# Cross-attention of a two-layer decoder: 64-row tiles for two groups, keys by 128, maxima in two-bank pairs, values three chunks at a time

### Which function is being tuned?

```python
def _L0_xattn_ref(query, key, value, Wq, Wk, Wv, Wo):
    rep = NUM_HEADS // NUM_KV_HEADS                     # 32 // 8
    q = (query @ Wq).reshape(b, sq, NUM_HEADS, HEAD_DIM).transpose(0, 2, 1, 3)
    k = (key @ Wk).reshape(b, sk, NUM_KV_HEADS, HEAD_DIM).transpose(0, 2, 1, 3)
    v = (value @ Wv).reshape(b, sk, NUM_KV_HEADS, HEAD_DIM).transpose(0, 2, 1, 3)
    k = jnp.repeat(k, rep, axis=1)
    v = jnp.repeat(v, rep, axis=1)
    scores = jnp.einsum('bhqd,bhkd->bhqk', q, k) * HEAD_DIM ** (-0.5)
    probs = jax.nn.softmax(scores, axis=-1)
    out = jnp.einsum('bhqk,bhkd->bhqd', probs, v)
    return out.transpose(0, 2, 1, 3).reshape(b, sq, DIM) @ Wo
```

### Which lines change?

Chunks of keys are 128 (the last 92) and no longer 125, in the context projection of the values too. In layer 0, two groups no longer share a contraction of 98 rows with zero blocks: one lies in partitions 0 to 49 and one in 64 to 113, so each matmul contracts 50 rows in one half of the array. In layer 1, tiles of maxima are 112 queries and never cross a group, and in layer 0 a tile that crosses a group is first computed whole for one group and then in part for the next. A unit of maxima fills two PSUM banks and one VectorE reduction takes both; there are two such pairs instead of three single banks. The transposes of maxima and outputs take turns in the same pairs, and one bank instead of two accumulates the output. The product with the values runs for three chunks at a time, and twelve exponential buffers replace six. The load of the values moves to the start of the window before.

```diff
-CH, NCH = 125, 12
+CH, NCH = 128, 12
+ROWS = [min(CH, SK - CH * k) for k in range(NCH)]
...
-                        mm = pe.matmul(self.vps[m % self.NB][0:CH, 0:256], c[:, k, m * CH:(m + 1) * CH],
+                        mm = pe.matmul(self.vps[m % self.NB][0:ROWS[m], 0:256], c[:, k, m * CH:m * CH + ROWS[m]],
...
-        GS = 1 if masked else 2
-        NS, SW = G // GS, GS * QG
-        TR = GS * HD
-        ZR = 3 * TR + (S if masked else 0)
+        NP_ = 1 if masked else 2
+        NS = G // NP_
+        ZR = 3 * HD + (S if masked else 0)
         KR = ZR + 2
+        SPAN = KR if masked else 64 + KR
+        MT = 2 * G if masked else 7
+        MP = 112 if masked else 128
+        NM = MT * PT // 2 if masked else MT * PT
...
-        PR, SR, MR = 6, 3, 3
+        PR, SR, MR = 2 * BU, 3, 2
...
-        mps = [a.ps(f"mps{n}") for n in range(MR)]
-
-        ops, TC = [a.ps(f"ops{h}") for h in range(2)], 256
+        mps = [a.ps(f"mps{n}", (128, 2, 512)) for n in range(MR)]
+        ops = a.ps("ops")
...
+        X, Y = 6, 19
+        BASE = NM + 1
+
+        def place(m):
+            return m + (m >= 6) + (m >= 18)
...
-            def maximum_unit(wb, m0, ib, ub, m):
-                if not (isinstance(wb, int) and wb == 0 and m < MR):
-                    pe.wait_ge(m_red, m0 + m + 1 - MR)
-                for row, rows, stack, c in pieces(t):
-                    mm = pe.matmul(mps[m % MR][row:row + rows, 0:NP], qst[ub][0:ZR, h * NS // 2 + stack, c:c + rows],
-                                   kst[ub][0:ZR, h * NS // 2 + stack, part * NP:(part + 1) * NP], start=True, stop=True)
+            def maximum_unit(bank, taken, ib, ub, m):
+                ge(pe, m_free, taken + 1 - MR)
+                for half in range(2):
+                    if masked:
+                        t, part = (2 * m + half) // PT, (2 * m + half) % PT
+                        mm = pe.matmul(bank[0:MP, half, 0:NP], qst[ub][0:ZR, t * MP:(t + 1) * MP],
+                                       kst[ub][0:ZR, t // 2, part * NP:(part + 1) * NP], start=True, stop=True)
+                        continue
+                    rows, keys = slice(64 * half, 64 * half + ZR), slice(m % PT * NP, (m % PT + 1) * NP)
+                    stack, lo, hi = PIECES[m // PT][0]
+                    at = m // PT * 128
+                    mm = pe.matmul(bank[:, half, 0:NP], qst[ub][rows, at:at + 128], kst[ub][rows, stack, keys], start=True, stop=True)
+                if not masked:
+                    for stack, lo, hi in PIECES[m // PT][1:]:
+                        for half in range(2):
+                            rows, keys = slice(64 * half, 64 * half + ZR), slice(m % PT * NP, (m % PT + 1) * NP)
+                            mm = pe.matmul(bank[lo - at:hi - at, half, 0:NP], qst[ub][rows, lo:hi], kst[ub][rows, stack, keys],
+                                           start=True, stop=True)
                 mm.then_inc(m_ps, 1)
...
+            def extra(bank, taken, wb, hb, wo, ho):
+                ge(pe, m_free, taken + 1 - MR)
+                if wb is not None:
+                    pe.wait_ge(mneg_sb, 2 * wb + hb + 1)
+                    mm = pe.transpose(bank[0:MH[hb], 1, 0:MP], mneg[hb][:, :], ident[0:MP, 0:MP])
+                if wo is not None:
+                    pe.wait_ge(o_sb, 2 * wo + ho + 1)
+                    for jh in range(2):
+                        mm = pe.transpose(bank[0:112, 0, jh * 128:(jh + 1) * 128], osb[ho][:, jh * 112:(jh + 1) * 112], ident[:, :])
+                mm.then_inc(m_ps, 1)
+
+            def pv_block(w, p0, i, u, b):
+                h = b // 4
...
+                for k in range(BC * (b % 4), BC * (b % 4) + BC):
+                    chunk = NCH * h + k
+                    pe.wait_ge(p_sb, p0 + 2 * chunk + 2)
+                    for c in range(4):
+                        x, side = (c // 2, c % 2) if masked else (c % 2, c // 2)
+                        g = 4 * h + c
+                        mm = pe.matmul(ops[32 * c:32 * c + 32, 0:QG],
+                                       v[u][0:ROWS[k], (k * G + g) * VS:(k * G + g) * VS + 32],
+                                       p[0:ROWS[k], (2 * chunk + x) % PR, side * QG:(side + 1) * QG],
+                                       start=(k == 0), stop=(k == NCH - 1))
+                    mm.then_inc(pv, 1)
...
             def window(w, i, u, first, last):
...
+                for b in range(NB):
+                    h = b // 4
+                    for j in range(BU):
+                        n = BU * b + j
+                        k, x = n // 2 % NCH, n % 2
...
+                        for side in range(2):
+                            if masked:
+                                rows, stack = slice(0, KR), 4 * h + 2 * x + side
+                            else:
+                                rows, stack = slice(64 * x, 64 * x + KR), 2 * h + side
+                            mm = pe.matmul(sps[n % SR][0:ROWS[k], side * QG:(side + 1) * QG],
+                                           kst[u][rows, stack, k * CH:k * CH + ROWS[k]],
+                                           qst[u][rows, stack * QG:(stack + 1) * QG], start=True, stop=True)
                         mm.then_inc(s_ps, 1)
...
+                        if j in (0, 1, 4) and not last:
+                            m = 3 * b + (0, 1, 4).index(j)
+                            if m < NM:
+                                maximum_unit(ring(u, place(m)), r0 + place(m), i if u == 0 else i + 1, 1 - u, m)
+                        if j == 2:
+                            if b > 0:
+                                pv_block(w, p0, i, u, b - 1)
+                            elif not (first and u == 0):
+                                pv_block(w - 1, p0 - NU, i - (1 - u), 1 - u, NB - 1)
+                        if j == 5 and b == 1:
+                            more = not (first and u == 0)
+                            extra(ring(u, x_at), r0 + x_at, w, 1, w - 1 if more else None, 1)
+                        if j == 5 and b == 5:
+                            extra(ring(u, y_at), r0 + y_at, None if last else w + 1, 0, w, 0)
...
+            def maximum(bank, taken, wb, m):
+                dve.wait_ge(m_ps, taken + 1)
...
+                nc.vector.tensor_reduce(out, bank[0:MP, :, 0:NP], AX.X, ALU.max).then_inc(m_free, 1)
```

More of the change, by code:

```diff
@@ L1270, in cross_attention @@
         const = a.sb("const", [2, SK], F16)
+        pad = a.sb("pad", [1, 1])
         if masked:
@@ L1287, in cross_attention, with load_kq @@
         s_ps, p_sb, pv = a.sem("s_ps"), a.sem("p_sb"), a.sem("pv")
-        m_ps, m_red, mneg_sb, mT_ps, mhi_sb, mlo_sb = (a.sem(n) for n in ("m_ps", "m_red", "mneg_sb", "mT_ps", "mhi_sb", "mlo_sb"))
-        o_sb, oT_ps, rden_sb, att_sb = (a.sem(n) for n in ("o_sb", "oT_ps", "rden_sb", "att_sb"))
+        m_ps, m_free, mneg_sb, mhi_sb, mlo_sb = (a.sem(n) for n in ("m_ps", "m_free", "mneg_sb", "mhi_sb", "mlo_sb"))
+        o_sb, rden_sb, att_sb = (a.sem(n) for n in ("o_sb", "rden_sb", "att_sb"))
         att_out = [a.sem(f"att_out{h}") for h in range(2)]
         block = ctx.enter_context(nc.Block())
-        KQ_DMAS = 3 + 3 * GS
-        def load_kq(sp, n, i, u, h):
+        KQ_DMAS = 6 * NP_
+        def load_kq(sp, n, u, h):
             stacks = slice(h * NS // 2, (h + 1) * NS // 2)
[L1297 to L1305, removed]
+            cols = slice(h * NS // 2 * QG, (h + 1) * NS // 2 * QG)
+            for half in range(NP_):
+                for r, part in enumerate((0, 0, 1)):
+                    rows = slice(64 * half + HD * r, 64 * half + HD * r + HD)
+                    sp.dma_start(kst[u][rows, stacks, :],
+                                 scr["k"][n, part, layer].rearrange("(a e d) t -> e d a t", e=NP_, d=HD)[half, :, stacks, :]
+                                 ).then_inc(k_in[u][h], 16)
+                for r, part in enumerate((0, 1, 0)):
+                    rows = slice(64 * half + HD * r, 64 * half + HD * r + HD)
+                    sp.dma_start(qst[u][rows, cols].rearrange("p (a c) -> p a c", c=QG),
+                                 scr["q"][part, n].rearrange("(a e d) c -> e d a c", e=NP_, d=HD)[half, :, stacks, :]
                                  ).then_inc(k_in[u][h], 16)
@@ L1320, in windows, with extras @@
                 one(B - U + u, B // U - 1, u, False, u == U - 1)
+        PIECES = [sorted([(g, max(128 * t, QG * g), min(128 * t + 128, QG * g + QG))
+                          for g in range(128 * t // QG, (128 * t + 127) // QG + 1)], key=lambda x: x[1] - x[2]) for t in range(7)]
+        def extras(last):
+            return (0, 1) if last else (X, Y)
         @block.sync
@@ L1327, in _ @@
             for u in range(U):
-                if not masked:
-                    sp.wait_ge(cleared, u + 2)
                 for h in range(2):
-                    load_kq(sp, u, 0, u, h)
-                sp.wait_ge(cleared, 1)
```

(129 more changed lines are left out.)

87 lines of the change are left out of this document (45 added, 42 removed).

### What does the profiler show before the change?

One profiled execution on the slowest core, in us unless ns is written; L12 is line 12 of the kernel. 1 busy time (PEld: TensorE's weight loads), 2 busy tenths in 40 slices (PEclk: granted clock), 3 DMA queues, 4 the chain that ended last, 5 costly groups with the idle time before them and its releaser, 6 DMA issues. The chain is left out here.

```text
span 2823.5 us, 54216 instructions
## 1 busy us (share of the span) xinstructions
PE 2572.8 (91%) x19114; PEld 1427.0 (51%) x19114; DVE 1594.1 (56%) x2822; ACT 1220.5 (43%) x2396; POOL 115.9 (4%) x84
## 2 busy tenths in 40 slices
PE   7999999999969999999978899996699999999976
PEld 4666676676742333333335676764144444444443
DVE  4344254344428888888814545444577666766726
ACT  3343243343323666666641222222066555555641
POOL 1011001101100000000000000000000000000000
PEclk9999999999987999999989999998599999999987
DMA  6433343343322222222150000000623222322120
GB/s 229 146 138 117 122 155 120 133 146 120 100 88 70 63 61 63 64 64 64 56 178 28 15 22 18 14 11 15 109 44 65 54 44 55 53 54 52 38 79 26
DMA packets 127278, 218.24 MB, mean 77 GB/s; under 512 B 63758, under 2 KB 73726, under 8 KB 127152
## 3 DMA queue, kind: packets, MB, share of 16 engines
q1 hardware_dynamic: 127152, 216.67, 27.4%
HBM read 148.83 MB, written 64.31 MB: 75 GB/s over the span
## 5 line engine op out<-in xcount | busy, mean ns | idle before, releaser
L1527 DVE TENSOR_REDUCE xa_mxp<-xa_mps 128x1 f32<-128x500 f32 x1344 | 870.5, 674 | 323.8 <-PE xa_mps L1402 322.2
L1498 ACT ACTIVATE xa_p<-xa_sps 125x448 f32<-125x448 f32 x1536 | 772.4, 542 | 547.3 <-PE xa_sps L1454 518.4
L1402 PE MATMUL xa_mps<-xa_kst,xa_qst 96*128 96x500 f16 (+4 forms) x1920 | 601.2, 404 | 62.4 <-DMA xa_qst<-xa_qsel 35.7
L1454 PE MATMUL xa_sps<-xa_qst,xa_kst 106*125 106x224 f16 (+1 forms) x2304 | 585.9, 312 | 21.9 <-ACT xa_p L1498 17.2
L1435 PE MATMUL xa_ops<-xa_p,xa_v 125*32 125x224 f32 x6144 | 467.5, 369 | 0.7 <-ACT xa_p L1498 0.7
L1454 PEld LDWEIGHTS xa_sps<-xa_qst,xa_kst 106*125 106x125 f16 (+1 forms) x2304 | 276.4, 138 | 346.4 <-ACT xa_p L1498 228.6
L1402 PEld LDWEIGHTS xa_mps<-xa_kst,xa_qst 96*128 96x128 f16 (+4 forms) x1920 | 170.6, 108 | 222.5 <-issue 120.5
L312 DVE SCALAR_TENSOR_TENSOR kv_klo<-kv_kps,kv_khi 128x500 f16<-128x500 f32 x96 | 65.2, 679 | 335.4 <-ACT kv_khi L268 335.4
L1435 PEld LDWEIGHTS xa_ops<-xa_p,xa_v 125*32 125x32 f32 x6144 | 128.1, 108 | 222.7 <-issue 150.8
L241 PE MATMUL kv_vps<-kv_whi,kv_chi 128*125 128x256 f16 x768 | 211.4, 275 | 13.4 <-ACT kv_vout L276 13.2
L241 PE MATMUL kv_vps<-kv_whi,kv_clo 128*125 128x256 f16 x768 | 209.4, 273 | 0.0
(11 more groups left out here) (175 smaller groups left out, 2473.4 us busy)
## 6 DMA issues: line engine op xcount, KB each, us to landing
kv_ctx<-in_ctxT SPq DMA_DIRECT2D x64, 750.0 KB, 4.2
xa_kst<-scr_k SPq DMA_DIRECT2D x192, 187.5 KB, 3.3
scr_v<-kv_vout SPq DMA_DIRECT2D x32, 804.7 KB
xa_v<-scr_v SPq DMA_DIRECT2D x32, 804.7 KB
scr_k<-kv_khi SPq DMA_DIRECT2D x16, 750.0 KB
scr_k<-kv_klo SPq DMA_DIRECT2D x16, 750.0 KB
scr_x<-sa_x SPq DMA_DIRECT2D x16, 256.0 KB, 2.4
ff_x<-scr_x SPq DMA_DIRECT2D x16, 256.0 KB
```

The costliest lines, as they stand in the source:

```text
L1402: mm = pe.matmul(mps[m % MR][row:row + rows, 0:NP], qst[ub][0:ZR, h * NS // 2 + stack, c:c + rows], kst[ub][0:ZR, h * NS // 2 + stack, par ...
L1454: mm = pe.matmul(sps[n % SR][0:CH, c * SW:(c + 1) * SW], kst[u][:, stack, ch], qst[u][:, stack, :], start=True, stop=True)
L1498: nc.scalar.activation(p[:, n % PR, :], sps[n % SR][0:CH, 0:QP], ACT.Exp).then_inc(p_sb, 1)
L1527: nc.vector.tensor_reduce(mxp[h][:, t, part:part + 1], mps[m % MR][:, 0:NP], AX.X, ALU.max).then_inc(m_red, 1)
```

### How long did it take before?

| | before |
|---|---|
| median of three runs | 2823.7 us (2821.02 to 2825.2) |
| span of the profiled execution | 2823.5 us |
| TensorE matmuls busy | 2572.8 us (91%) |
| VectorE busy | 1594.1 us (56%) |
| ScalarE busy | 1220.5 us (43%) |
| moved by DMA | 218.24 MB, mean 77 GB/s |

### What was expected?

The prediction took TensorE to bound both cross-attention stages. Gains of 105 us in the second, 55 us in the first and perhaps 15 us in the context stage led to 2,650 us, between 2,560 and 2,745.

### What happened to the run time?

The edit saved 3.8% of the run time.

The kernel after takes 2710.97 us (median of four runs, 2707.99 to 2724.42) against 2823.22 us (2821.02 to 2825.2): 112 us less, a ratio of 0.9615 with a 95% interval from 0.9591 to 0.9639. The profiled execution of after spans 2706.0 us.

A forecast was written before the change was run, and what follows sets the result against it.

The forecast's parts named there:

- forecast 105 us: Second cross-attention stage (layer 1): 44.6 us a batch element falls to about 37.5, so 15 x 7 = 105 us gained.
- 5.0 for the tiles: Layer 1: 24 of 72 maximum matmuls of 500 columns go, 24 x 0.208 = 5.0 us a batch element.
- 2 for the grouping: Layer 1: values in eight blocks instead of 24 steps interrupt other matmuls less often, taken as 2 us a batch element.
- 1.5 for waits: Layer 1: two-bank maxima with only two buffers, charged 1.5 us of waits a batch element.
- weight loads: Layer 1: some exposed loads go with the dropped matmuls; 128-wide ones may take 99 ns against 138; no total given.
- forecast 55 us: First cross-attention stage (layer 0): about 32 us expected a batch element, 16 x 3.5 = 55 us gained.
- the 32 us: Layer 0, a batch element: TensorE's time falls until VectorE at 27.7 us and ScalarE at 26.7 us come close.
- 30 x 0.21 = 6.3 us instead of 10: Layer 0, a batch element: 60 maximum matmuls instead of 48, but run side by side in pairs on the row halves.
- the same 448 columns as now: Layer 0: a score unit costs TensorE unchanged column time, in two loads instead of one.
- 15 us in the context stage: Context stage: 128-wide loads for its values give perhaps 15 us.
- The strongest way to the other side: Halves not overlapping: layer 0 3.5 us longer a batch element; maxima stall both stages 5 us; 2,850 us; slower had 0.05.

### Why was the prediction right, and where its terms were off?

The forecast was 2,650 us between 2,560 and 2,745, faster with 0.93. The kernel took 2,711 us, 112 less and not 174. The main causes of the measured gain are two parts that make TensorE change less often between kinds of tile: the product with the values in blocks of three chunks, which alone made the kernel before 95 us faster (2725.4), and whole tiles of 112 queries in layer 1, which alone made it 73 us faster (2747.1). Together, without the rest of the change, they took 2662.7 us. The rest of the change gives 48 us of this back; by the profiles it loses 35 us in layer 1 and 19 in layer 0 and gains 9 in the context stage. For layer 0 the run with shorter reductions shows the long reductions on only two two-bank pairs as the cause; for layer 1 the waits in the traces point there, and no run shows it.

**Layer 1, forecast 105 us, measured 84.** The forecast set 44.6 us a batch element against 37.5 and took the difference 15 times. The fifteen elements that compute maxima took 43.4 us on average before and 37.6 after. So the level after the change was met. 18 of the missing 21 us lie in the starting value: it was read from one stretch of 100 us in which every second element was a long one, with a pause of ScalarE of up to 4 us for which the profile shows no wait, and in the whole layer only five of the fifteen are. 2 us more lie in the last element, which became longer.

That the level was met is in part luck. The terms that are given a size, 5.0 for the tiles, 2 for the grouping and 1.5 for waits, lead from 44.6 to 39.1 us and not to 37.5; the other 1.6 us would have to come from weight loads, which the forecast did not size. With keys by 125 the changed kernel was only 5.0 us longer in this layer, 0.3 us a batch element. For the tiles, the pitches give 4.7 us, since three-piece tiles took 0.65 us and whole ones 0.21; measured alone it is 5.3 in an ordinary element. The grouping alone is worth (675.7 - 618.1) / 16 = 3.6 us: 24 steps at 0.56 us against eight blocks of 1.36 are 2.6 us; in an ordinary element the gain was 2.1 us and in the five long ones about 7, since TensorE hardly waits for ScalarE's pauses any more. The charge of 1.5 us for waits on the two buffers was too low. With three single banks and both parts the layer took 556 us, with the pairs and the rest 591: 35 us, or 2.3 us a batch element more. TensorE's waits for a free pair in this layer come to 43.0 us in the changed kernel (39.5 for a reduction, 3.5 for another copy out of the pair), 2.9 us a batch element, and its waits for a free single bank to 11.5 us in the kernel with the two parts alone; the 31.5 us between them are most of the 35. These waits hid the grouping's gain: taking the grouping out of the changed kernel left layer 1 at 587 us.

**Layer 0, forecast 55 us, measured 24.5.** The forecast was 32 us a batch element, with no charge for waits on the two pairs, though it had one for layer 1. This is the step that failed: with reductions of 678 in place of 1196 ns, and the same matmuls, the layer went from 540 to 513.5 us, which is 32.1 us a batch element. The long reductions on two pairs take 27 of the missing 30.5 us. The grouping alone had brought the layer to 522.5.

The forecast's reason for the 32 us held in part: "each pair uses the two row halves and should run side by side, 30 x 0.21 = 6.3 us instead of 10". The pairs do, but a tile that crosses a group is done twice, with a change of tile width in between: of the 21 units (a tile of 128 queries by 500 keys, in both halves) of a batch element 12 at 0.22 us and 9 at 0.32 + 0.32 take 8.4 us. Before, 36 whole tiles at 0.21 and 6 in two pieces at 0.33 took 9.5 us, so the gain is about 1 us and not 3.7. The grouping, to which the forecast gave nothing in this layer, made up for it with 2.6 us, and scores of opposite halves side by side, which it priced "the same 448 columns as now", helped too. On the pairs the Trainium skill, page TensorEngine Tiling (Array Packing), section Theoretical Speedup, promises "Up to 2×" for contractions of at most 64 rows; the trace agrees where a tile is in one piece, with 0.22 us for two matmuls against 0.21 for one.

**Why a change of kind costs.** Whole tiles are followed after 0.21 us, while two pieces of 64 queries, side by side, take 0.33, and pieces of 64, 32 and 32 take 0.65, of which the two of 32 start together 0.33 us after the first; a step of values between other work cost 0.56 us where inside a block it costs 0.45. The same page, section Key Properties, says that changing the tiling mode, not just the tile, drains the engine. The trace agrees in that every change of width costs time: one way in and out of the 32-column mode cost about (0.56 - 0.45) x 1.5 = 0.16 us, if a block of three pays it once.

**128-wide weight loads, forecast as a help in the scores and 15 us in the context stage.** The loads did go from 136 to 98 ns (134 to 95 in layer 0), and they were mostly hidden: with keys by 125 the changed kernel was 23 us slower, of which the two layers make up only 12. In the context stage the value matmuls start every 0.11 us with loads of 137 and of 98 ns alike. The 8.7 us that it gained come from a store, of which the last section tells. The page TensorE: Matmul & The Clock Gate of the Trainium skill, section Weight-path perf modes, says that a fast load is taken when there are 128 weights that are not fp32; by the durations this case agrees (the last chunk's load of 92 columns took 122 ns in the same kernel where 128 took 98), but the time hardly hangs on it.

**The strongest way to the other side** had the halves not overlapping and stalls of 5 us in both layers. Neither came in that size: the halves did overlap, and the stalls were 1.8 us a batch element in layer 0, as measured with the shorter reductions, and by the waits in the trace up to 2.9 in layer 1. What the forecast did not weigh at all is that layer 0 can lose the full clock. From 900 to 1400 us the granted clock of the changed kernel was 0.97 to 1.00. With the values one chunk at a time it stayed at 0.50 through the whole layer and the kernel took 3033.7 us; without the row halves it was 0.71 and the kernel took 2885.2.

What stays open: whether the pairs account for all of the 35 us of layer 1, or the one output bank has a share, since only layer 0 was run with shorter reductions; how much of the grouping's gain in layer 1 belongs to the twelve exponential buffers that came with it, and what ScalarE's pauses are; and what the row halves are worth at a full clock.

### What carries over to other kernels?

Count the changes between kinds of matmul tile (whole array, column pieces, row halves), not only columns: read the pitch from start to start in a timeline, each pattern by itself, and group work of one kind. Take the starting value of a stage from the whole stage and not from one stretch. A bigger evacuation unit is paid in buffers: one reduction of 1196 ns on two pairs made TensorE wait 43 us in layer 1, where three single banks at 670 ns made it wait 11.5. When several parts are changed at once, put each alone into the old kernel; here two of them made a better kernel (2662.7 us) than the whole.

### What did the hardware show that was not expected?

A store of 125 partitions was much slower here than one of 128. The last store of the values stands alone at the end of the context stage. Busy time by stretch of before and then of after, from 826 to 830 us, where no engine works (clock, DMA share and GB/s at the end):

```profile
826.00:830.00 4.00, 0.00 (x0) 0.00 (x0) 0.00 (x0) 0.00 (x0) 0.00 (x0) 0.50 0.31 132
```

```profile
826.00:830.00 4.00, 0.00 (x0) 0.00 (x0) 0.00 (x0) 0.00 (x0) 0.00 (x0) 0.50 0.52 213
```

From 822 to 826 us after even has 0.91 and 216 GB/s, before 0.34 and 96. The store is issued at 822 us in both kernels. Layer 0 could start loading at 838.6 us before and at 830.6 after, and with keys by 125 in the changed kernel at 838.4 again. The Trainium skill, page DMA: Bandwidth & Descriptors, section Why a DMA increments its semaphore by 16 and not by 1, says that the number of engines is the largest up to 16 that divides the slowest dimension on both sides. By this rule 125 gives five engines and 128 gives sixteen; five of sixteen is a share of 0.31, which is what the row of before shows.

The granted clock can stay at its lower level, 1.2 GHz, with TensorE recorded as busy throughout: 299 of 300 us at 0.50, for all of layer 0, in the kernel with contractions of 50 rows and single steps of values. The kernel before, with 98 rows, was at 1.00 in the same layer. Which of its properties holds the clock down was not told apart.
